# Router logits from the attention's own operands, low halves after the maxima, residual between two scatters

### What does this kernel compute?

```python
n1 = layernorm(x)                                   # no scale, no shift
wq, wk, wv = n1 @ wq_w.T + wq_b, ctx @ wk_w.T + wk_b, ctx @ wv_w.T + wv_b   # 16 heads
attn = softmax(wq @ wk.T / 4) @ wv                  # per batch and head, 128 x 128
x1 = x + attn @ wo_w.T + wo_b
n2 = layernorm(x1)
router = sigmoid(n2 @ gate_w + gate_b)              # 16 numbers a token
values, experts = top_k(router, 2); values /= sum(values)
mlp = lambda wg, wu, wd: (silu(n2 @ wg) * (n2 @ wu)) @ wd
out = x1 + shared mlp + sum over the two experts of value * expert mlp
```

### Which lines change?

Before, the logits are `n2 @ gate_w` with n2 = (x1 - mean) * r2 (r2 is one over the second norm's deviation). Since x1 = x + bias + o @ wo, and the mean can be folded in the weights, the logits are r2 * (n1 @ c / r1 + o @ (wo @ c) + bias @ c) with c = `gate_w` less its column means. The kernel after makes `router_c` = c and the 16 further columns of `wo_sb` = wo @ c once, at steps 3 to 6. `n1 @ c` is made from the transposed first norm `xn_t`, which is there already, for batch i-6; ScalarE scales it by `spread1` (a new 128x1 product on GpSimd), GpSimd adds the bias. The output projection is 272 columns wide and brings the rest. VectorE adds the two (`logits`, new) and multiplies by r2 where it added the gate's bias. The two transposes of `xn2` and ScalarE's copy of them are gone.

Three more moves: VectorE takes the low halves of projections of the step before right behind the maxima, rather than at the step's end; GpSimd's residual bias add stands between the two scatters; the weights of expert tiles 0 and 1 are copied at the attention's last step without tiles (`DRAIN - 1`). PSUM banks b6 and b7 change places, two of the second part's table stages come later, and `TAIL0` is 46 instead of 48.

```diff
-        ps_wo = b6[:, 0:D]
+        ps_wo = b7[:, 0:D + E]
-        ps_xn = b7[:, 0:D].rearrange("p (c t) -> p c t", c=DC)
-        ps_x2 = b7[:, D:2 * D].rearrange("p (c t) -> p c t", c=DC)
-        ps_router = b7[:, E:2 * E]
+        ps_xn = b6[:, 0:D].rearrange("p (c t) -> p c t", c=DC)
+        ps_router = b6[:, 0:E]
...
 # GpSimd
-                for m in range(2):
-                    if q.exists():
-                        scatter_free(q, m)
-                        stand(q, m)
-                        scatter(q, m)
+                if q.exists():
+                    ...scatter 0
                 if r.exists():
                     g.tensor_tensor(x_res[...], x_sb[...], attn_bias[:], ALU.add)
+                if q.exists():
+                    ...scatter 1
                 if n.exists():
                     norm_pow(n, ...)
+                if a.exists():
+                    after(pool, S["x_logits_kept"], a)
+                    g.tensor_tensor(x_logits[a.slot8][:], x_logits[a.slot8][:], router_bias[:], ALU.add)
+                if n.exists():
+                    spread(n)                    # spread1 = ve1 * rstd1, 128x1
...
 # ScalarE
-                if p.exists():
-                    copy(xn2_t[p.slot][:], ps_x2).then_inc(S["x2_kept"], 1)
...
+                if a_.exists():
+                    a.activation(x_logits[a_.slot8][:], ps_router, ACT.Identity, scale=spread1[a_.slot8][:, 0:1])
...
 # VectorE
+                for job in projections_at(i.before(1)):     # behind max_lo; was at the end, projections_at(i)
+                    v.scalar_tensor_tensor(qk_lo[kind][:], ps_proj(job), qk_bias[...], qk_hi[kind][:], ...)
                 if w.exists():
-                    v.tensor_tensor(x1[w.slot][:], ps_wo, x_res[w.slot8][:], ALU.add)
+                    v.tensor_tensor(x1[w.slot][:], ps_wo[:, 0:D], x_res[w.slot8][:], ALU.add)
+                    v.tensor_tensor(logits[w.slot][:], ps_wo[:, D:D + E], x_logits[w.slot8][:], ALU.add)
...
-                    v.tensor_tensor(key[p.slot][:], ps_router, gate_bias[:], ALU.add)
+                    v.scalar_tensor_tensor(key[p.slot][:], logits[p.slot][:], mv2[p.slot][:, 2:3], gate_bias[:], ALU.mult, ALU.add)
+                                                             # ahead of normalise_x(n) now, with the rank
...
+                if i.number == DRAIN - 1:
+                    for n in range(2):
+                        stage(Batch(0, n, TILES, TURN))
...
 # TensorE
                 if w.exists():
-                    after(pe, S["x1_done"], w.before(1))
+                    after_up_to(pe, S["xnt_kept"], i.before(1))
+                    after_up_to(pe, S["x_logits_kept"], a.before(1))
...
+                    after(pe, S["logits_done"], w.before(1))
+                    after(pe, S["rank_done"], k.before(1))
                     for c in range(DC):
                         m = mm(ps_wo, o_t[w.slot][:, c, :], wo_sb[:, c, :], c == 0, c == DC - 1)   # 272 columns
...
-                if p.exists():
-                    after(pe, S["xn2_done"], p)
-                    for c in range(DC):
-                        m = t.transpose(ps_x2[:, c, :], xn2[p.slot4][:, c * P:(c + 1) * P], ident[:])
...
-                        m = mm(ps_router, xn2_t[p.slot][:, c, :], router_sb[:, c, :], ...)
+                        m = mm(ps_router, xn_t[quad_of(a).slot][:, c, ...], router_c[:, c, :], ...)
...
+                if i.number == 5:
+                    turn_to_fold()               # 6 transposes
+                if i.number == 6:
+                    fold()                       # 6 products of 16 columns
```

More of the change, by code:

```diff
@@ L135, in xattn_moe_kernel @@
     LEAD = 8
+    KNOWN = 6
     SLOTS = H // 2
@@ L141, in xattn_moe_kernel @@
     HELD = 2
-    TAIL0 = SPLIT // 2 - HELD + 2
+    TAIL0 = SPLIT // 2 - HELD
     WIDE = D + 2
@@ L192, in xattn_moe_kernel @@
         wv_sb = sb("wv_sb", [P, DC, D])
-        wo_sb = sb("wo_sb", [P, DC, D])
+        wo_sb = sb("wo_sb", [P, DC, D + E])
         router_sb = sb("router_sb", [P, DC, E])
+        router_c = sb("router_c", [P, DC, E])
+        router_bias = sb("router_bias", [P, E])
         gu_sb = sb("gu_sb", [P, DC, 2 * I])
@@ L257, in xattn_moe_kernel @@
         xn2 = [sb(f"xn2_{n}", [P, WIDE]) for n in range(4)]
-        xn2_t = two("xn2_t", [P, DC, P])
+        spread1 = [sb(f"spread1_{n}", [P, 1]) for n in range(8)]
+        x_logits = [sb(f"x_logits{n}", [P, E]) for n in range(8)]
+        logits = two("logits", [P, E])
         key = two("key", [P, E])
@@ L343, in room_of @@
             return q.before(1) if q.number <= TAIL0 else q.before(2)
-        ps_count = b7[:, 2 * E:3 * E]
+        ps_count = b7[:, D + 3 * E:D + 4 * E]
         ps_rows = [b4[0:1, 0:TC[0] * P], b7[0:1, 0:TC[1] * P]]
@@ L365, in xattn_moe_kernel @@
             ot_made ot_kept wo_made x1_done stats2_done mv2_done ve2_done rstd2_done xn2_done
-            x2_turned x2_kept logits_made biased_done key_done topv_done topi_done expert_done
+            x_logits_made x_logits_kept x_logits_done spread1_done logits_done folded folding biased_done key_done topv_done topi_done expert_done
             chosen_done chosen_bf_done gate_exp norm_kept rank_made seen_done
@@ L426, in _ @@
             sp.dma_start(wv_sb[:], chunked(wv_t)).then_inc(wv_in, 16)
[L427 removed]
+            for dst, src in ((bv_col[:], wv_b), (wo_sb[:, :, 0:D], chunked(wo_t)), (wo_b_row[:], wo_b), (gate_b_row[:], gate_b),
                              (router_sb[:], chunked(gate_w))):
@@ L588, in norm_pow, with spread @@
                                 ALU.pow).then_inc(done, 1)
+            def spread(b):
+                after(pool, S["rstd1_done"], b)
+                after(pool, S["x_logits_kept"], b.before(8))
+                g.tensor_tensor(spread1[b.slot8][:], ve1[b.slot][:], mv1[b.slot][:, 2:3], ALU.mult
+                                ).then_inc(S["spread1_done"], 1)
             def scatter_free(b, k):
@@ L613, in label @@
                               ).then_inc(S["labelled"], 1)
-            norm_pow(Batch(0, 0, BATCHES), ve1, mv1, S["ve1_done"], S["xn_done"], S["rstd1_done"])
+            norm_pow(Batch(0, 0, BATCHES, 8), ve1, mv1, S["ve1_done"], S["xn_done"], S["rstd1_done"])
+            spread(Batch(0, 0, BATCHES, 8))
             for n in range(PARTS):
@@ L630, in step @@
                 n, r, w, k, q = i.before(-1), i.before(5), i.before(LEAD + 2), i.before(LEAD + 4), i.before(LEAD + 5)
-                for m in range(2):
-                    if q.exists():
-                        scatter_free(q, m)
-                        stand(q, m)
-                        scatter(q, m)
+                a = i.before(KNOWN + 1)
+                if q.exists():
+                    scatter_free(q, 0)
+                    stand(q, 0)
+                    scatter(q, 0)
                 if r.exists():
@@ L644, in step @@
                                     ALU.add).then_inc(S["x_res_done"], 1)
+                if q.exists():
+                    scatter_free(q, 1)
+                    stand(q, 1)
+                    scatter(q, 1)
                 if n.exists():
                     norm_pow(n, ve1, mv1, S["ve1_done"], S["xn_done"], S["rstd1_done"])
+                if a.exists():
+                    if a.number == 0:
+                        pool.wait_ge(S["folded"], 1)
+                    after(pool, S["x_logits_kept"], a)
+                    g.tensor_tensor(x_logits[a.slot8][:], x_logits[a.slot8][:], router_bias[:],
+                                    ALU.add).then_inc(S["x_logits_done"], 1)
+                if n.exists():
+                    spread(n)
                 if k.exists():
@@ L686, in step @@
                 b, s, o = i.before(3), i.before(LEAD), i.before(LEAD + 1)
-                w, p = i.before(LEAD + 2), i.before(LEAD + 3)
+                w, p, a_ = i.before(LEAD + 2), i.before(LEAD + 3), i.before(KNOWN)
                 def exps(pair):
@@ L722, in step @@
                     exps(2)
+                if a_.exists():
+                    after(act, S["x_logits_made"], a_)
+                    after(act, S["spread1_done"], a_)
+                    after(act, S["logits_done"], a_.before(8))
+                    a.activation(x_logits[a_.slot8][:], ps_router, ACT.Identity, scale=spread1[a_.slot8][:, 0:1]
+                                 ).then_inc(S["x_logits_kept"], 1)
                 if p.exists():
@@ L823, in keep_biases, with keep_turned, keep_folded @@
                 dve.wait_ge(setup_pe, 1)
-                v.tensor_copy(attn_bias[:], b6[:, 0:D])
-                v.tensor_copy(gate_bias[:], b6[:, D:D + E]).then_inc(setup_done, 1)
+                v.tensor_copy(attn_bias[:], b7[:, 0:D])
+                for c in range(DC):
+                    v.scalar_tensor_tensor(router_c[:, c, :], b7[:, D + E:D + 2 * E], 2.0 / D, router_sb[:, c, :],
+                                           ALU.mult, ALU.add)
```

(129 more changed lines are left out.)

8 lines of the change are left out of this document (1 added, 7 removed).

### Where does the old version spend its time?

One profiled execution on the slowest core, in us unless ns is written; L12 is line 12 of the kernel. 1 busy time (PEld: TensorE's weight loads), 2 busy tenths in 40 slices (PEclk: granted clock), 3 DMA queues, 4 the chain that ended last, 5 costly groups with the idle time before them and its releaser, 6 DMA issues.

```text
span 1781.1 us, 60533 instructions
## 1 busy us (share of the span) xinstructions
PE 1721.1 (97%) x18460; PEld 1326.9 (74%) x18460; DVE 1516.5 (85%) x6256; ACT 1089.7 (61%) x2658; POOL 895.5 (50%) x1608
## 2 busy tenths in 40 slices
PE   6899999999999999999999997999999999999988
PEld 3567666666666666666666665889999989999977
DVE  5789899998999999999999987777777778888878
ACT  2465666656565565666656653555555567777777
POOL 3255565555555555555555554756666552222310
PEclk9999999999999999999999999999999999999999
DMA  7766677777777777777676642545555568888878
GB/s 202 182 183 187 185 198 211 200 197 205 208 193 212 188 208 207 190 195 191 178 188 190 170 135 88 173 151 167 165 164 168 164 198 262 265 266 264 278 256 274
DMA packets 237541, 352.08 MB, mean 198 GB/s; under 512 B 32035, under 2 KB 187044, under 8 KB 229028
## 3 DMA queue, kind: packets, MB, share of 16 engines
q1 hardware_dynamic: 211108, 276.61, 56.2%
q0 software_dynamic: 26112, 71.60, 11.7%
HBM read 196.79 MB, written 151.29 MB: 195 GB/s over the span
## 4 chain that ended last, share of the span: by engine, by line
PE 86%; DVE 7%; issue 3%; DVEq 1%; DMA 1%; ACT 1%; POOL 0%; SPq 0%; POOLq 0%; ACTq 0%
PE b L1227 49%; PE ps_s L1227 23%; PE b L1307 3%; PE ps_s L1414 3%; PE b L1271 2%; DVE neg_max L867 2%; PE b L1293 1%; PE b L1445 1%; PE ps_s L1302 1%; PE b L1298 1%; DVEq L395 1%; DVE k_room L1172 1%; DVE xn_t L1165 1%; DMA q_room<-halves 1%; DVE v_room L1121 1%
## 5 line engine op out<-in xcount | busy, mean ns | idle before, releaser
L663 POOL DMA_INDIRECT expert_out<-probs,dest x288 | 282.4, 981 | 306.7 <-ACT probs L679 168.5
L587 POOL TENSOR_TENSOR mv<-ve,minus_half 128x1 f32<-128x1 f32 x256 | 142.7, 557 | 367.0 <-DVE ve L837 367.0
L1227 PE MATMUL ps_s<-xn_t,probs 128*128 128x128 f32 x2304 | 305.4, 276 | 4.6 <-DVE v_room L1121 4.6
L867 DVE TENSOR_REDUCE neg_max<-ps_s 128x8 f32<-128x1024 f32 x256 | 300.3, 1215 | 5.7 <-PE ps_s L1227 5.7
L601 POOL DMA_INDIRECT expert_in<-xn,slot_int x256 | 261.3, 1021 | 71.5 <-issue 70.7
L693 ACT ACTIVATE probs<-ps_s 128x1024 f32<-128x1024 f32 x256 | 248.1, 1021 | 70.8 <-PE ps_s L1227 70.8
L1227 PEld LDWEIGHTS ps_s<-xn_t,probs 128*128 128x128 f32 x2304 | 280.8, 192 | 4.9 <-issue 4.8
L1227 PE MATMUL b<-v_room,k_room 128*128 128x256 f32 x576 | 176.8, 389 | 6.1 <-DVE k_room L1172 2.4
L1118 DVE COPY probs<-eg_sb 128x512 f32 x288 | 126.4, 439 | 45.0 <-PE ps_s L1227 31.5
L762 ACT ACTIVATE xn_t<-ps_s 128x128 f32<-128x128 f32 x288 | 79.8, 277 | 133.9 <-PE ps_s L1227 133.9
L679 ACT ACTIVATE probs<-b 128x256 f32<-128x256 f32 x288 | 110.3, 383 | 78.4 <-PE b L1227 74.9
(11 more groups left out here) (176 smaller groups left out, 3907.2 us busy)
## 6 DMA issues: line engine op xcount, KB each, us to landing
x_all<-expert_in SPq DMA_DIRECT2D x288, 129.0 KB, 2.3
k_room<-halves SPq DMA_DIRECT2D x128, 256.0 KB, 4.2
q_room<-halves SPq DMA_DIRECT2D x128, 256.0 KB, 4.0
q_room<-expert_out SPq DMA_DIRECT2D x64, 512.0 KB, 5.3
halves<-qk_hi SPq DMA_DIRECT2D x192, 128.0 KB
x_all<-in_x SPq DMA_DIRECT2D x128, 128.0 KB, 3.8
c_t<-in_ctx_t SPq DMA_DIRECT2D x32, 512.0 KB, 5.0
halves<-qk_lo SPq DMA_DIRECT2D x128, 128.0 KB
```

The lines of the kernel that those rows point to most:

```text
L587: g.tensor_tensor(target[b.slot][:, 2:3], source[b.slot][:], minus_half[:], ALU.pow).then_inc(done, 1)
L663: g.indirect_dma_start(ys_dram[:, :], bass.IndirectOffsetOnAxis(ap=dest[four_of(d).slot4][:, d.slot4:d.slot4 + 1], axis=0), ye[d.slot8], N ...
L867: v.tensor_reduce(neg_max[s.slot][:, pair:pair + 2, :], ps_s[:, pair:pair + 2, :].rearrange("p r (c t) -> p r c t", c=HC), axis=AX.X, op=A ...
L1227: return t.matmul(dst, left, right, start=first, stop=last, skip_group_check=shared)
```

### How fast was the old version?

| what | value |
|---|---|
| median of 3 runs | 1783.73 us (1783.16 to 1786.61) |
| profiled execution, own time | 1782.87 us |
| its span in the trace | 1781.1 us |
| mean granted TensorE clock | 0.994 of full speed |
| PE busy (TensorE matmul) | 1721.1 us, 97% |
| DVE busy (VectorE) | 1516.5 us, 85% |
| ACT busy (ScalarE) | 1089.7 us, 61% |
| POOL busy (GpSimd) | 895.5 us, 50% |

### Did it help?

The edit saved 0.85% of the run time.

| what | before | after |
|---|---|---|
| median of 4 runs | 1784.48 us | 1767.86 us |
| lowest to highest | 1783.16 to 1786.61 | 1766.67 to 1774.01 |
| ratio to before, 95% interval | | 0.9915 (0.9901 to 0.9929) |
| profiled execution, own time | 1782.87 us | 1774.01 us |
| its span, mean granted clock | 1781.1 us, 0.994 | 1772.2 us, 0.989 |

The kernel is 16.6 us faster by the medians. The execution profiled after is the slowest of its four: the others took 1766.7 to 1767.9 us at a mean clock of 0.994 or 0.995. Its clock is low where the attention ends, and most of the 6 us that it took longer probably lie there. So its steps and its expert tiles can be compared with before, but that stretch only with care.

The account below looks back on a forecast made before the run. The prediction took TensorE to bound the attention, with VectorE a near second. From 1783.7 us it took 27 us for 128 steps, folding and tile weights about cancelling, giving 1757 us, range 1744 to 1771.

Parts of the forecast that it names:

- TensorE bounds the attention: Attention steps: TensorE, busy 97% of the span, sets the step of 8.26 us; VectorE, about 90% busy, is near second.
- the two meet once a step: Attention step: TensorE's transpose of the maxima can start only when VectorE has written the low parts.
- Net work: 0.17 us a step: TensorE in the attention: two xn2 transposes removed (0.22 us), 16 output projection columns added (0.05 us).
- The chain over VectorE shortens by about 0.3 us: Attention step: maxima start about 0.3 us earlier once the 0.75 us low-halves operation stands behind them.
- The forecast's saving of 0.17 to 0.28 us a step: Attention: each step shortens by that much, likeliest 0.21 us, 27 us over 128 steps.
- the forecast's way to the slower side: Attention: VectorE, with one more operation and low halves tied, becomes the limit; 0.1 us a step, 1797 us; slower 0.06.
- Folding costs 1 to 2 us, tile weights in the drain give about as much: Outside the steps: folding at the start costs 1 to 2 us, tile weights copied in the drain give about that back.

### Why was the prediction right in its direction and too large in its size?

Forecast was 1757 us in a range of 1744 to 1771; measured 1767.86, inside. The direction holds and so does the price of what is added on TensorE, but the step of the attention saves far less than was said, and about half of the gain came from pieces that were all but left out of the sum.

**The main cause of the measured time.** It has two halves. In the attention, whose step is counted here from TensorE's first scores to the next step's, VectorE's chain (maxima of the scores, their high parts by a CAST, their low parts) sets when TensorE may go on. Its end moved only 0.05 us forward within the step, because GpSimd's second scatter now lies on the CAST, and the step went with it, from 8.21 us to 8.16 and 8.25 in turn, with a few at 8.03, the mean from 8.24 to 8.18. That is 5.4 us over the 96 steps that follow the 16th; 2.7 us more come over the last 15, less 2 to 3 us that are lost at the start, where the weights' folding stands: 5 us in all. Outside the steps, putting the weights of the first two tiles, the table steps and the last pass's start back where they were cost 8.5 us of 16.6. The remaining 3 us were not taken apart.

**"TensorE bounds the attention" and "the two meet once a step".** The second is what counts. With TensorE's work of two transposes a step put back, 28 us in all, the kernel took 1766.2 us against 1767.9: nothing. With the low halves back at the end of VectorE's step but the two transposes of xn2 still gone, the usual step was 8.21 us, exactly that of before. So for the steps up to the 112th the removed transposes by themselves are worth nothing; they only make room for a shorter chain on VectorE. That room is needed once the chain is short: with the second scatter held back, the same 28 us of transposes lengthened the step from 8.03 to 8.14 us and the kernel by 11.5. A busy share of 97% did not show this.

**"Net work: 0.17 us a step" on TensorE.** Right: 0.22 us for the two transposes that go, less 0.05 for 16 added columns. The output projection with 272 columns takes 1.02 us to the start of the next work (628.46 to 629.48) against 0.97 with 256: 0.05, as forecast.

**"The chain over VectorE shortens by about 0.3 us": this step was sized wrong.** The maxima start 0.44 us into the step, not 0.63: 0.19 earlier. They cannot start sooner, since there they wait for TensorE's first scores. Of these 0.19, the CAST behind them gave 0.13 to 0.15 back: it took 0.32 us on average in place of 0.17. The cause is a collision that the forecast did not look for. GpSimd issues its second scatter 1.3 us later in the step, 2.2 to 3.2 us into it instead of 0.9 to 1.9. About half of that is the bias add, which now stands ahead of it (with the add behind both scatters it started at 1.6), and most of the other half the low halves in the middle of VectorE's step (with them back at its end it also started at 1.6). The CAST, which starts at 2.83, ends only when the scatter does. The runs showed it as the cause: with this scatter held back until the low parts were written, the CAST took 0.17 us in every step, the step 8.03, and the kernel 1753.4 us. The forecast's saving of 0.17 to 0.28 us a step, likeliest 0.21, is what the change gives without the collision: 0.18.

The Trainium skill states in "SBUF — State Buffer", section "Who interferes with whom", that a VectorE cast in a two-port mode and GpSimd contend for one shared pair of ports, and that the one that comes second blocks fully. The traces agree for a CAST that starts 0.56 us or more into a scatter: in 93 or 94 of 104 steps of three kernels it ended at most 0.03 us from the scatter's end. They do not agree that the pair is held for the whole instruction: CASTs that started 0.28 to 0.50 us into a scatter, five in each of the three kernels, took 0.17 us, so here the measurement decides.

**The residual between the two scatters** got no price in the forecast. With it behind both again the kernel took 1787.7 us, 20 us more than with the whole change, since the 0.65 to 0.74 us add then lies on the CAST and holds it for 0.45 or 0.53 us. Without that move the kernel is 3 to 7 us slower than before (the interval of its ratio): the forecast's way to the slower side was open, though by this collision and not, as it said, by VectorE's added operation.

**"Folding costs 1 to 2 us, tile weights in the drain give about as much".** The start, where the folding stands, became 2 to 3 us longer (first scores at 37.2 us in place of 35.0, the 17th at 176.6 in place of 173.7); no run took the folding alone away, and in the other kernels with it the first scores came at 35.9 to 38.1. The tile side was mis-sized: TensorE's wait for the first tile's weights fell from 4.6 to 1.65 us, two waits of 1.1 and 1.9 us for the second part's tables went, and so did waits of 0.84 us in the last pass (four before, two after). With all of these pieces put back the kernel took 1776.3 us. The diff moved the table steps in plain sight, and the forecast did not go to the stretch where they run.

The sizes partly cancelled: 27 us were forecast for the steps and 8 came, nothing for the rest and 8 to 9 came. That the time lies inside the range is in part luck: without the pieces outside the steps it was 1776.3 us, outside it.

### What carries over to other kernels?

Where two engines hand work to each other within a loop step, find the last arrival at each meeting and follow that chain; taking work from the engine that arrives first moves nothing by itself, however busy it looks. When a change shifts an engine that is off the chain, look at what its instructions now lie upon: here a scatter that came 1.3 us later in the step took most of the gain in the steps, and one wait added on GpSimd gave 14.5 us. A move of table or copy work in the diff deserves a look at the idle times of the stretch in which it runs, even when it seems small.

### What did the runs show of the hardware?

A CAST on VectorE from float32 to bfloat16, 128 x 16, both in SBUF, that takes 0.17 us alone, ended within 0.03 us of the end of GpSimd's indirect scatter (1 us) when it started 0.56 us or more into it, and was untouched when it started 0.17 to 0.50 us into it. Two reductions that read PSUM took 2.34 to 2.36 us together in every step read of all eight kernels (200 to 1050 us), beside the scatters and the add.

A TENSOR_TENSOR on VectorE with both inputs in SBUF was not held by a scatter when it started 0.49 to 0.70 us into it (0.17 or 0.18 us, five times in each of three kernels), but was held by GpSimd's 128 x 256 add (0.54 and 0.62 us, ending 0.04 us after it). Two of them in the kernel before started 0.37 and 0.39 us into a scatter and took 0.73 and 0.71 us, to 0.1 us past its end:

```profile
L881 DVE TENSOR_TENSOR max_parts<-neg_max,max_parts 128x16 bf16<-128x16 f32 x109 | 20.2, 185 | 3.7
```

The mean of 185 ns hides them. Two that started 0.24 us into a scatter, in the kernel with the low halves at the end of the step, took 0.18. Why the same operation is held at 0.38 us and not at 0.24 or 0.5 was not tried.

TensorE was granted less of its clock where the attention ends and its waits are longest (0.5 to 1.65 us in the kernel after), 0.76 from 1060 to 1110 us in the kernel after against 0.93 before. It was at the lower of its two levels (1.2 of 2.4 GHz) for 24 us of the stretch 1060 to 1110 us in the one, 7 in the other and 3 in the profile with the transposes done twice. That differs between executions of nearly the same kernel, and it accounts for some 6 us between single executions: from the 128th first scores to the end the kernel after took 693.6 us, with the transposes done twice 687.3.
